# A GRU with an int8 layer behind it: the biases spread on TensorE, weights stored piece by piece, one table load, and x(1)'s products moved among the last weight pieces

## The diff under test

- `biases` is 2 rows (one for each half) instead of 128. ScalarE's queue loads it into the gi buffer; VectorE sums the r and z parts; TensorE, behind the second piece, multiplies the rows by columns of the identity that are broadcast to 64, so that each half's partitions hold its row; VectorE copies the banks to `bias_all`. GpSimd no longer sums biases.
- W_ih, W_hh_rz and W_hh_n lie in memory in the order of the pieces that are loaded, each piece contiguous.
- ScalarE begins with a one-column sigmoid, and issues the load of the first half of x(0). The load of its second half moves from behind the second piece to behind the fourth, x(1)'s from behind the tenth to behind the eighth, and ScalarE's copy of x(1) from behind the tenth copy to behind the ninth.
- 18 of the 24 products of x(1) stand behind the last three pieces, six behind each; six stay behind the transpose of h0.
- In the last step h_n's bias is put into the PSUM bank by two products ahead of the step, in place of three idle-time products, and VectorE's addition goes.
- At the end, the stores of the pair before the last stand ahead of the stores of the last step.
- One warming product fewer (6 for 7), and VectorE takes the first pair's gi in the order 0, 1, 2 for 2, 0, 1.

```diff
-            load_x0(0)
             for piece, (k, i) in enumerate(PIECES):
-                sp.dma_start(wih[:, i, k], W_ih[:, (i * K + k) * RZ:(i * K + k + 1) * RZ]).then_inc(wih_loaded[piece], 16)
-                if piece == 1:
+                sp.dma_start(wih[:, i, k], W_ih[i, k]).then_inc(wih_loaded[piece], 16)
+                if piece == 3:
                     load_x0(1)
-                if piece == 9:
+                if piece == 7:
                     load_x(1, 1)
             sp.wait_ge(wih_loaded[7], 16)
             sp.dma_start(h[:, 0], h0[:]).then_inc(h0_loaded, 16)
-            sp.dma_start(bias_rows[:].rearrange("p v c -> p (v c)"), biases[:]).then_inc(biases_loaded, 16)
...
+            sp.wait_ge(tail0_y_ready, 1)
+            for half in range(2):
+                sp.dma_start(out_steps[T - 2, :, half * HALF:(half + 1) * HALF], tail_y[HEADS[half], 0]
+                             ).then_inc(tail_stored, 16)
             sp.wait_ge(last_y_ready, 1)
             sp.dma_start(out_steps[T - 4], y_tok[0:B, 0]).then_inc(tail_stored, 16)
+            sp.wait_ge(tail1_y_ready, 1)
+            sp.dma_start(out_steps[T - 1, :, 0:HALF], tail_y[HEADS[0], 1]).then_inc(tail_stored, 16)
...
             split_x_lo(1, 1)
-            pool.wait_ge(biases_loaded, 16)
-            pool.tensor_tensor(bias_rzn[:, 0:RZ], bias_rzn[:, 0:RZ], bias_hh[:, 0:RZ], ALU.add
-                               ).then_inc(biases_ready, 1)
             pool.wait_ge(wih_lo_ready, len(PIECES))
...
         def _(act):
+            act.dma_start(x_raw[:, 0, 0:2].rearrange("p k n -> p (k n)"), x_cols[0, :, 0:2 * P]).then_inc(x0_loaded[0], 16)
+            act.wait_ge(ones_ready, 1)
+            act.activation(inv_wide[:, 0:1], ones[:, 0:1], ACT.Sigmoid).then_inc(table_ready, 1)
+            act.dma_start(bias_rows, biases[:]).then_inc(biases_loaded, 16)
...
-                if piece == 9:
+                if piece == 8:
                     split_x_hi(1, 1)
...
+                        act.wait_ge(last_y_ready, 1)
+                        act.dma_start(out_steps[T - 3], y_tok[B:P, 0]).then_inc(tail_stored, 16)
                         act.wait_ge(tail1_y_ready, 1)
                         act.dma_start(out_steps[T - 1, :, HALF:], tail_y[HEADS[1], 1]).then_inc(tail_stored, 16)
-                        act.wait_ge(last_y_ready, 1)
-                        act.dma_start(out_steps[T - 3], y_tok[B:P, 0]).then_inc(tail_stored, 16)
...
+                if piece == 2:
+                    dve.wait_ge(biases_loaded, 16)
+                    dve.tensor_tensor(bias_rows[:, 0:RZ], bias_rows[:, 0:RZ], bias_rows[:, 3 * HALF:3 * HALF + RZ], ALU.add
+                                      ).then_inc(bias_rz_summed, 1)
...
-            dve.wait_ge(biases_ready, 1)
+            dve.wait_ge(biases_spread, 2)
+            dve.tensor_copy(bias_all[:, 0:RZ], ps_rz[:]).then_inc(biases_ready, 1)
+            dve.tensor_copy(bias_all[:, RZ:], ps_n[:]).then_inc(biases_ready, 1)
+            dve.wait_ge(biases_ready, 2)
...
+                    if has_bias_in_psum(t):
+                        dve.wait_ge(rz_ready, t + 1)
+                        dve.tensor_tensor(gate, ps_n[:, 0:HALF], rz[:, 0:HALF], ALU.mult).then_inc(r_hn_ready, 1)
+                    else:
+                        dve.tensor_tensor(gate, ps_n[:, 0:HALF], bias_hn, ALU.add
+                                          ).then_inc(hn_b_ready, 1)
...
+            def hn_bias(t_next):
+
+                pe.wait_ge(h_ready, t_next)
+                for half in range(2):
+                    pe.matmul(ps_n[half * B:(half + 1) * B, 0:HALF], ident[:, half * B:half * B + 1].broadcast_to([P, B]), bias_hn,
+                              start=True, stop=False)
...
-                    keep_clock(3)
+                    hn_bias(T - 1)
...
+            def second_gi(n):
+
+                k, i = n // 2, n % 2
+                if n == 0:
+                    pe.wait_ge(x_lo_ready, 1)
+                for part, (xs, ws) in enumerate(PARTS):
+                    last = pe.matmul((ps_ffn, ps_gi_d)[i][:], xs[:, 1, k], ws[:, k, i * RZ:(i + 1) * RZ],
+                                     start=(k == 0 and part == 0), stop=(k == K - 1 and part == 2))
+                if k == K - 1:
+                    last.then_inc(gi_done[i], 1)
+
+            def spread_biases():
+
+                def rows_of(bank_, cols, vec):
+
+                    for half in range(2):
+                        last = pe.matmul(bank_[half * B:(half + 1) * B, cols], ident[0:2, half:half + 1].broadcast_to([2, B]),
+                                         vec, start=True, stop=True)
+                    return last
+
+                pe.wait_ge(ident_ready, 1)
+                pe.wait_ge(biases_loaded, 16)
+                rows_of(ps_n, slice(0, HALF), bias_rows[:, RZ:3 * HALF])
+                rows_of(ps_n, slice(HALF, RZ), bias_rows[:, 3 * HALF + RZ:]).then_inc(biases_spread, 1)
+                pe.wait_ge(bias_rz_summed, 1)
+                rows_of(ps_rz, slice(0, RZ), bias_rows[:, 0:RZ]).then_inc(biases_spread, 1)
+
...
             for piece in range(len(PIECES)):
+                if piece == 2:
+                    spread_biases()
                 pe.wait_ge(wih_hi_ready, piece + 1)
...
+                if piece >= 9:
+                    second_gi(2 * piece - 18)
+                    second_gi(2 * piece - 17)
             pe.wait_ge(wih_lo_ready, len(PIECES))
             first_gi(len(PIECES) - 1, 2)
...
             transpose_h(0, 0)
-            gi_matmuls(1, 1, 0, range(K))
-            gi_matmuls(1, 1, 1, range(K))
+            second_gi(6)
+            second_gi(7)
```

More of the change, by code:

```diff
@@ L50, in gru_int8_kernel @@
         ffn_w = sb("ffn_w", [P, K, D], BF16)
-        bias_rows = sb("bias_rows", [P, 2, 3 * HALF])
-        bias_rzn, bias_hh = bias_rows[:, 0], bias_rows[:, 1]
-        bias_hn = bias_hh[:, RZ:]
+        bias_all = sb("bias_all", [P, 4 * HALF])
+        bias_rzn, bias_hn = bias_all[:, 0:3 * HALF], bias_all[:, 3 * HALF:]
         warm = sb("warm", [P, 4 * P], BF16)
@@ L88, in gru_int8_kernel @@
         gi = sb("gi", [P, 2, 2, 3 * HALF])
+        bias_rows = gi[0:2, 1].rearrange("p t c -> p (t c)")
         h = sb("h", [P, 2, HALF])
@@ L138, in gru_int8_kernel @@
         biases_ready, ffn_w_ready = sem("biases_ready"), sem("ffn_w_ready")
+        biases_spread, table_ready = sem("biases_spread"), sem("table_ready")
+        bias_rz_summed = sem("bias_rz_summed")
         wih_hi_ready, wih_lo_ready = sem("wih_hi_ready"), sem("wih_lo_ready")
@@ L188, in gru_int8_kernel @@
         LAST = PAIRS - 1
-        WARM = 7
+        WARM = 6
         def is_step(t, which):
@@ L203, in after_wino, with has_bias_in_psum @@
             return not isinstance(trip, int) or 0 < trip <= W_LAST + 1
+        def has_bias_in_psum(t):
+            return isinstance(t, int) and t == T - 1
         def gi_count(p, i):
@@ L285, in _ @@
             sp.dma_start(h[:, 0], h0[:]).then_inc(h0_loaded, 16)
-            sp.dma_start(bias_rows[:].rearrange("p v c -> p (v c)"), biases[:]).then_inc(biases_loaded, 16)
             for i in range(K):
-                sp.dma_start(whh_rz[:, i], W_hh_rz[:, i * N0:(i + 1) * N0]).then_inc(whh_rz_loaded[i], 16)
+                sp.dma_start(whh_rz[:, i], W_hh_rz[i]).then_inc(whh_rz_loaded[i], 16)
             for j in range(2):
-                sp.dma_start(whh_n[:, 2 * j:2 * j + 2].rearrange("p k n -> p (k n)"),
-                             W_hh_n[:, 2 * j * RZ:(2 * j + 2) * RZ]).then_inc(whh_n_loaded[j], 16)
+                sp.dma_start(whh_n[:, 2 * j:2 * j + 2].rearrange("p k n -> p (k n)"), W_hh_n[j]).then_inc(whh_n_loaded[j], 16)
             load_x(2, 0)
@@ L474, in _ @@
             for piece, (k, i) in enumerate(PIECES):
-                if piece in (0, 2):
-                    part = slice(piece, piece + 2)
-                    act.wait_ge(x0_loaded[piece // 2], 16)
+                if piece in (0, 4):
+                    part = slice(piece // 2, piece // 2 + 2)
+                    act.wait_ge(x0_loaded[piece // 4], 16)
                     act.activation(x_hi[:, 0, part], x_raw[:, 0, part], ACT.Copy).then_inc(x0_hi_ready, 1)
@@ L495, in _ @@
             split_t_hi(T3, 1)
-            act.wait_ge(biases_ready, 1)
+            act.wait_ge(biases_ready, 2)
             for half, tile in enumerate((bias_first, bias_step)):
@@ L553, in _ @@
             for piece, (k, i) in enumerate(PIECES):
-                if piece in (0, 2):
-                    part = slice(piece, piece + 2)
-                    dve.wait_ge(x0_hi_ready, piece // 2 + 1)
+                if piece in (0, 4):
+                    part = slice(piece // 2, piece // 2 + 2)
+                    dve.wait_ge(x0_hi_ready, piece // 4 + 1)
                     dve.tensor_tensor(x_lo[:, 0, part], x_raw[:, 0, part], x_hi[:, 0, part].bitcast(F32), ALU.subtract
                                       ).then_inc(x0_lo_ready, 1)
+                if piece == 2:
```

(30 more changed lines are left out.)

## What the kernel has to compute

```python
# x [64 sequences, 64 steps, 512], h0 [64, 512], W_ih and W_hh [512, 1536], biases [1536], all f32
gi = x @ W_ih + b_ih
gh = h @ W_hh + b_hh
r, z = sigmoid(i_r + h_r), sigmoid(i_z + h_z)
n = tanh(i_n + r * h_n)
h = (1 - z) * n + z * h                       # 64 steps, one after another
scale = max(max|h|, eps) / 127                # per token
q = clip(round(h / scale), -128, 127)         # int8
out = x + float16((q @ weight.T) * scale * w_scale + bias)
```

## The kernel as it stood

| what | value |
|---|---|
| median of 3 runs | 662.16 us |
| the profiled execution's own time | 662.6 us |
| its span | 660.8 us |
| TensorE matmul busy | 646.1 us, 98% |
| VectorE, GpSimd, ScalarE busy | 506.2, 301.2, 152.8 us |
| granted TensorE clock | 1.0 |
| TensorE busy from 5 to 17 us | 10.00 of 12 us |
| DMA share from 5 to 17 us | 0.99, 342 GB/s |
| biases load | 768 KB, 6.8 us from issue to landing |

### Profiler output for the unedited kernel

How to read it: one execution, slowest core, us unless ns; L and a number is a source line. 1 busy time by engine, 2 the same in 40 slices (tenths; PEclk the granted TensorE clock), 3 DMA queues, 4 the chain that set the end, 5 groups by cost and what they waited for, 6 DMA issues and landing times.

```text
span 660.8 us, 10603 instructions
## 1 busy us (share of the span) xinstructions
PE 646.1 (98%) x3423; PEld 364.8 (55%) x3454; DVE 506.2 (77%) x1106; ACT 152.8 (23%) x338; POOL 301.2 (46%) x366
## 2 busy tenths in 40 slices
PE   7999999999999999999999999999999999999996
PEld 4655555555655655555655655655555655655543
DVE  6679778777777887778787777887778787786676
ACT  6522212121221312212121221312212121211111
POOL 1882434553543644434553543644435543532224
PEclk9999999999999999999999999999999999999999
DMA  8620111021111102011020111102111020121111
GB/s 293 256 65 0 33 33 49 23 58 32 40 39 48 48 16 64 32 32 48 19 60 32 37 42 48 48 16 64 32 32 48 16 64 32 34 63 33 33 32 49
DMA packets 18960, 33.64 MB, mean 51 GB/s; under 512 B 3072, under 2 KB 4224, under 8 KB 18944
## 3 DMA queue, kind: packets, MB, share of 16 engines
q1 hardware_dynamic: 18784, 33.24, 17.1%
q10 hardware_dynamic: 160, 0.20, 0.1%
HBM read 25.03 MB, written 8.39 MB: 51 GB/s over the span
## 4 chain that ended last, share of the span: by engine, by line
PE 93%; DMA 2%; POOL 2%; issue 1%; SPq 1%; DVE 1%; ACT 0%; DVEq 0%
PE ps_rz L899 34%; PE ps_gi_rz L1002 20%; PE ps_n L906 16%; PE ps_gi_n L1002 9%; PE ps_ffn L923 4%; PE ps_gi_d L1002 3%; PE ps_hT L886 2%; PE ps_gi_rz L878 2%; PE ps_hT L915 1%; POOL wih L355 1%; DMA bias_rows<-biases 1%; DMA wih<-W_ih 1%; PE ps_gi_n L878 1%; PE ps_gi_rz L930 1%; SPq L279 0%
## 5 line engine op out<-in xcount | busy, mean ns | idle before, releaser
L899 PE MATMUL ps_rz<-whh_rz,hT 128*64 128x512 f32 x1024 | 233.8, 598 | 0.0
L422 POOL TENSOR_TENSOR zh<-rz,h 128x256 f32<-128x256 f32 x64 | 46.9, 732 | 310.7 <-ACT rz L511 310.7
L899 PEld LDWEIGHTS ps_rz<-whh_rz,hT 128*64 128x64 f32 x1024 | 67.8, 136 | 133.1 <-issue 110.0
L906 PE MATMUL ps_n<-whh_n,hT 128*64 128x256 f32 x1024 | 121.4, 379 | 0.0
L906 PEld LDWEIGHTS ps_n<-whh_n,hT 128*64 128x64 f32 x1024 | 73.5, 137 | 64.3 <-issue 36.5
L511 ACT ACTIVATE rz<-ps_rz 128x512 f32<-128x512 f32 x64 | 38.2, 597 | 244.8 <-DVE ps_rz L807 244.8
L807 DVE TENSOR_TENSOR ps_rz<-ps_rz,gi 128x512 f32<-128x512 f32 x64 | 44.8, 699 | 46.1 <-PE ps_rz L899 46.1
L471 ACT ACTIVATE hT<-ps_hT 128x256 f32<-128x256 f32 x64 | 24.5, 384 | 122.0 <-PE ps_hT L886 122.0
L1002 PE MATMUL ps_gi_rz<-wih_hi,x_hi 128*128 128x512 f32 x112 | 49.9, 445 | 0.0
L517 ACT ACTIVATE ps_n<-ps_n 128x256 f32<-128x256 f32 x64 | 23.6, 368 | 111.9 <-DVE ps_n L825 111.9
L350 POOL TENSOR_TENSOR x_lo<-x_raw,x_hi 128x512 fp32r<-128x512 f32 x31 | 40.0, 1291 | 12.6 <-ACT x_hi L460 12.6
(11 more groups left out here) (165 smaller groups left out, 1088.7 us busy)
## 6 DMA issues: line engine op xcount, KB each, us to landing
x_raw<-x_cols SPq DMA_DIRECT2D x31, 256.0 KB, 2.5
x_tok<-x SPq DMA_DIRECT2D x62, 128.0 KB, 2.6
out<-y_tok SPq DMA_DIRECT2D x61, 128.0 KB, 2.3
wih<-W_ih SPq DMA_DIRECT2D x12, 256.0 KB, 6.1
whh_rz<-W_hh_rz SPq DMA_DIRECT2D x4, 512.0 KB, 8.9
whh_n<-W_hh_n SPq DMA_DIRECT2D x2, 512.0 KB, 9.8
bias_rows<-biases SPq DMA_DIRECT2D x1, 768.0 KB, 6.8
x_raw<-x_cols SPq DMA_DIRECT2D x2, 128.0 KB, 3.3
```

Source lines behind the costliest of these rows:

```text
L422: pool.tensor_tensor(zh[:], rz[:, HALF:RZ], h[:, s % 2], ALU.mult).then_inc(zh_ready, 1)
L899: last = pe.matmul(ps_rz[half * B:(half + 1) * B, :], hT[:, slot, 2 * j + kh], whh_rz[:, i, half * RZ:(half + 1) * RZ], start=(i == 0), st ...
L906: last = pe.matmul(ps_n[half * B:(half + 1) * B, 0:HALF], hT[:, slot, 2 * j + kh], whh_n[:, i, half * HALF:(half + 1) * HALF], start=(i == ...
```

## Expected

The prediction took TensorE, busy for 98% of the span, to bound the kernel, so gains lay at both ends. Head 1.2, step 0 0.7 and tail 1.3 summed to 3.2 us: 658.9 us, range 657.6 to 660.4.

## On the chip

Change in run time: +0.4%.

The changed kernel takes 665.12 us (median of 6 runs, 664.32 to 665.43) where the kernel before took 662.13 us beside it (6 runs, 661.25 to 663.17): a ratio of 1.004, 95% interval 1.0027 to 1.0053. By the medians it is slower by 0.45%, and 658.9 us had been forecast. The profiled execution took 664.45 us, with a span of 662.6 us.

What follows compares the result with a forecast made beforehand.

Steps and rivals of the forecast that it cites:

- head term: Kernel's beginning: 18 products of x(1) move up, so the first recurrent products start near 21.5 us, about 1.2 us sooner.
- Step 0: First recurrent step: the second table load goes and GpSimd is some 3 us sooner, saving about 0.7 us.
- Tail: Kernel's end: no bias addition in the last step (0.46 us) and reordered stores (0.84 us), together 1.3 us.
- The other side: Head: biases land late, near 11 us; products behind slip some 4 us, time about 663.5 us; chance of slower 0.03.

## Looking back

### Why the prediction was wrong

**Main cause.** The changed kernel is slower by 3.0 us because TensorE runs the beginning of the kernel, from its first real product at 5.16 us up to 13.93 us in the traced execution, at 1.2 GHz instead of 2.4. That costs 4.2 us. With three more warming products and nothing else changed (9 instead of 6), an execution that kept the upper level reached step 0's first recurrent products at 21.40 instead of 25.58 us and took 659.86 us, where the traced execution of the changed kernel took 664.45. Nearly all of the 4.18 us can be found product by product: 1.03 us in the five products ahead of the bias products (2.43 us at the lower level, 1.40 at the upper), 1.74 us in the six bias products, which spread the biases over the partitions (3.61 and 1.87), 1.22 us in the six behind them (2.73 and 1.51), and 0.18 us in the one in which the clock rises. Of twelve timed runs with nine warming products five took 659.71 to 660.55 us, about the upper end of the range that had been forecast (657.6 to 660.4): the low clock is most of what separates forecast and result.

**What made the clock low.** As far as the runs show, two parts of the change together. One warming product was taken away, and the six bias products, two rows deep, were put behind the second weight piece. The kernel before with one warming product fewer lost nothing (662.69 us, ratio 0.9999). The changed kernel with the warming product put back lost most of its excess (662.28 us), though three of its twelve runs stayed near 665 us; in the traced execution the clock, up at first, fell within the bias products to 0.50 and stayed there for some 6 us. With six warming products and the bias products moved behind the eighth piece the clock rose 4.5 us sooner, and the time was 662.16 us, all ten runs from 661.68 to 663.21; of the 4.18 us that gave back 2.23. With six warming products and the bias products early, all six runs lie from 664.3 to 665.4 us. With nine warming products and the bias products early, seven of twelve runs still took some 1.8 us more than the other five. So in the changed kernel's traced execution the clock isn't up yet when the bias products come, and while they run, and for 2.7 us of ordinary products behind them, it doesn't rise.

**The step that failed.** It is the head term: the first recurrent products were to start 1.2 us sooner than before, and they started 2.90 us later. The prediction let x(1)'s products begin at 14.1 us, when GpSimd would have their low part, and added 30 x 0.235 + 0.4 = 7.45 us for what was left then. That rest was right: from x(1)'s first product at 18.21 us to step 0 at 25.58 it took 7.37 us. The low part was in time as well, at 12.18 + 1.28 = 13.46 us. What failed is the start. x(1)'s products began at 18.21 us, 4.1 us late, because TensorE was still busy with x(0)'s products and the bias products. The prediction had no term for that time: it said nothing of the clock there, which in the kernel before was up from about 6 us, and put the bias products into idle time at no cost. At the lower level the products ahead of 13.93 us took 0.43 us each where they take 0.23 at the upper one, and the bias products took 3.61 us. The Trainium skill, in the page "TensorE: Matmul & The Clock Gate", Part 1, says that a throttled clock is the state from which TensorE starts, and that the number of slow products varies from run to run of one kernel. The traces agree with both: the warming products start 0.43 us apart in each, and one program was at the upper level from 5.5 us to the end of the head in one execution and below it from 8.9 to 12.2 us in another.

**What held.** The order was right: 21.5 us had been forecast for the first recurrent products, and with nine warming products and the clock up they came at 21.40 us, x(1)'s first product at 14.02 where 14.1 had been forecast. But that agreement at 14.1 us is luck. GpSimd's low part, which was to set it, ended at 12.07 + 1.30 = 13.37 us there, and x(1)'s products began at 14.02 because TensorE was busy with x(0)'s until then. And the idle time in which the bias products were to hide was no longer there. The loads moved 394 GB/s from 5 to 9 us where they had moved 325, and with the clock up TensorE had no idle time from 5.14 to 21.40 us, so that the 1.87 us of bias products lie on the path even then.

**Step 0.** 0.7 us had been forecast from the second table load that goes and from GpSimd, which was to be sooner; the step took 9.25 us for 9.99, which is 0.74. But the kernel before with one warming product fewer, its second table load still in place at 25.20 us, also took 31.79 - 22.54 = 9.25 us: there the bias sum on GpSimd began at 16.89 us for 18.56, and the table load ended, at 26.48 us, before the sigmoid's input was ready at 26.95. So the change's own share of the 0.74 us is not shown. The 9.99 us were those of one execution; a single trace can't tell a lasting cost from a late load.

**Tail.** 1.3 us had been forecast, 0.84 from the order of the stores and 0.46 from the bias addition of the last step, and 0.93 came. The order of the stores gave what it was to give: from the start of the last step to the end of the last issue it takes 14.20 us for 15.09, 0.89 less. The bias addition that was taken away gave nothing: VectorE ended its rounding 0.34 us sooner, at 655.70 + 0.42 = 656.12 us, but the transposes behind it began at 656.66, when the sixteen idle-time products that TensorE runs from 653.20 us were through; from the start of the last step that is 10.56 us, and before it was 10.57. This is read from the two traces; fewer idle-time products were not tried.

**The other side.** The way to slower that the prediction named was a late load of the biases. It wasn't late: VectorE could sum them at 6.35 us. The bias products did turn the result, but not by a wait: moving them back, and nothing else, gave 3.0 us.

**What stays open.** With nine warming products and the bias products moved back, two of six runs were still some 1.7 us longer than the other four (medians 662.25 and 660.52 us), with a lower mean clock; no trace shows where. So a fall of the clock may need no bias product, and that it falls because of them, where it was up, is not proven. And the middle of the kernel differed by 0.5 us between single executions (601.45 before, 601.98 after, 601.55 in the execution with nine warming products) without any tie to the change.

### What to carry to other kernels

Where a kernel's beginning is short of TensorE time, price each product there by the level of the clock that it will meet, and ask of every edit near it (a warming product fewer, a small odd product put in a gap) whether the clock will still be up behind it; a warming product of 0.4 us and bias products of 1.9 us moved 4 us of the head here. Read the spacing of equal products, not the busy share: a TensorE that is busy without a gap can be at half its rate. And where times fall into groups, take several runs, compare the mean granted clock of each group, and trace an execution of each before a cause is named; the low clock in the changed kernel's head doesn't show in its mean granted clock, which is 0.998 to 1.0.

### What the runs showed of the hardware

- The column of the granted clock does not show every low stretch. In the changed kernel it reads 1.00 from 5 to 9 and from 9 to 14 us (rows below), where the products start 0.43 us apart; with a seventh warming product, where the clock had been up and fell, it reads 0.84 and 0.50 in the same stretches. With the bias products moved back it reads 1.00 from 5 to 9 us as well, and the clock rose at 9.4. What it seems to lack is the time ahead of the first rise.

```profile
5.00:9.00 4.00, 3.84 (x13) 2.31 (x15) 3.91 (x8) 3.54 (x8) 0.00 (x0) 1.00 1.04 394
9.00:14.00 5.00, 5.00 (x15) 2.61 (x12) 4.02 (x7) 3.89 (x7) 1.28 (x1) 1.00 1.06 395
```

- TensorE's clock fell while the engine was busy without a gap, in and just behind the bias products (with seven warming products busy for 3.96 of 4.00 us from 5 to 9 us, with nine for all of the 4.00), while idle gaps of up to 1.17 us between ordinary products in the kernel before did not bring it down.
- One program, one chip, two groups of times: with nine warming products 659.7 to 660.6 and 661.3 to 662.3 us, told apart by the mean granted clock, 0.999 in the one and 0.996 or 0.997 in the other.
